# DMA transposes and a loop two to three tiles deep in the attention stages of an 8-core transformer layer

### Which function is being tuned?

```python
def attn(x, Wq, Wk, Wv, Wr):            # x: layernormed, [8, 4096, 1024]
    query = einsum('bsd,de->bse', x, Wq); key_ = ...Wk; value = ...Wv
    alpha = softmax(query * SCALE, axis=-1)
    global_query = sum(query * alpha, axis=1)
    p = global_query[:, None, :] * key_
    beta = softmax(p * SCALE, axis=-1)
    global_key = sum(p * beta, axis=1)
    u = global_key[:, None, :] * value
    return query + einsum('bsd,de->bse', u, Wr)

x = x + attn(layernorm(x), Wq, Wk, Wv, Wr)
x = x + ffn(layernorm(x), ...)          # 6 experts, top 2 of a sigmoid gate, and a shared branch
```

### What was edited?

It touches stages A, B and C; stage D's own code stays. The layernormed tiles of A and C, and Wv, are transposed by DMA from the SyncE queue, SBUF to SBUF, in place of 8 TensorE transposes and a copy out of PSUM for each. The freed PSUM gives three pairs of banks in place of two. The work of a tile is issued in pieces over several turns of the loop: in turn i TensorE multiplies tile i, VectorE and ScalarE do the maximum and exponentials of tile i-1, VectorE the products of tile i-2, and TensorE the column sum of tile i-3. In A, x has five buffers, and query plus x is formed before the exponentials. The two query sums share one bank by way of a [128, 3] operand with a zero column; the second row reaches its place by a small DMA. B waits once for all of SyncE's DMAs. C begins behind a barrier, as its buffers reuse B's memory, and its store of transposed tiles moves from ScalarE's queue to GpSimd's.

```diff
-        P = [psa(f"P{i}", [128, 512], F32) for i in range(4)] + [None, None]
-        ptb = psa("ptb", [128, 1024], BF16)
-        pg = psa("pg", [128, 8], F32)
+        P = [psa(f"P{i}", [128, 512], F32) for i in range(6)]
-        xb = [sba(f"xb{i}", [128, DM], F32) for i in range(3)]
+        xb = [sba(f"xb{i}", [128, DM], F32) for i in range(5)]
...
-            for c in range(NC_K):
-                E("t", lambda o, c=c, par=par: o.transpose(
-                    ptb[:, c*128:(c+1)*128], ln1_bf[par][:, c*128:(c+1)*128],
-                    ident[:]),
-                  reads=[lnk, "ident"], writes=["ptb"], tag=f"A_tr{i}_{c}")
-            E("s", lambda o, i=i: o.activation(
-                out=ln1T_v[:, :, i*128:(i+1)*128], in_=ptb_v,
-                func=AF.Identity, bias=0.0, scale=1.0),
-              reads=["ptb"], writes=[f"ln1T{i}"], tag=f"A_ev{i}")
+        def A_TRD(i):
+            E("y", lambda o, i=i: o.dma_start(
+                out=ln1T_v[:, :, i*128:(i+1)*128], in_=ln1_bf[i % 3][:],
+                transpose=True),
+              reads=[f"ln1_bf{i % 3}"], writes=[f"ln1T{i}"], dma=True,
+              tag=f"A_trd{i}")
...
             for i in range(NTA):
-                A_MM(i)
-                if i > 0:
-                    A_GQ(i - 1)
                 if i + 2 < NTA:
-                    A_LOAD(i + 2)
-                A_POST(i)
-                if i + 2 < NTA:
-                    A_TR(i + 2)
-            A_GQ(NTA - 1)
+                    A_LN(i + 2)
+                A_MM_ = MM16(i, "wA0", wA_v[0], "A")
+                if i >= 3:
+                    A_GQ(i - 3)
+                if i >= 1:
+                    A_P1(i - 1)
+                    A_EXP(i - 1)
+                if i >= 2:
+                    A_P2(i - 2)
+                if i + 3 < NTA:
+                    A_LDX(i + 3)
+                if i + 1 < NTA:
+                    A_TRD(i + 1)
...
+        ln1T_done = pl.queue_flush("y")
...
+        def B_WVTD(c_):
+            E("y", lambda o, c_=c_: o.dma_start(
+                out=wA_v[0][:, :, c_*128:(c_+1)*128],
+                in_=wA[2][:][:, c_*DM:(c_+1)*DM], transpose=True),
+              reads=["wA2"], writes=["wA0", "wvT"], dma=True,
+              tag=f"B_wvtd{c_}")
...
             for i in range(NT):
-                B_MM(i)
-                if i > 0 and 'g' in KB:
-                    B_GK(i - 1, extra=fold_evs)
-                if 'w' in KB and i % 4 == 3:
-                    B_WVT(i // 4)
-                if 'p' in KB:
-                    B_POST(i)
+                MM16(i, "wA1", wA_v[1], "B", lnread=False,
+                     extra=[ln1T_done])
+                if i >= 3 and 'g' in KB:
+                    B_GK(i - 3, extra=[fold_ev])
+                if i >= 1 and 'p' in KB:
+                    B_P1(i - 1)
+                    B_EXP(i - 1)
+                if i >= 2 and 'p' in KB:
+                    B_P2(i - 2)
+                if i % 4 == 0 and 'w' in KB:
+                    B_WVTD(i // 4)
...
+        def C_TRD(i):
+            E("y", lambda o, i=i: o.dma_start(
+                out=ln2st_v[:, :, (i % 8)*128:(i % 8 + 1)*128],
+                in_=ln2_bf[i % 2][:], transpose=True),
+              reads=[f"ln2_bf{i % 2}"], writes=[f"ln2st{i % 8}"], dma=True,
+              tag=f"C_trd{i}")
...
         if 'C' in PH:
+            C_LD(0)
             for i in range(NT):
-                C_LD(i)
-                C_MM(i)
-                if i > 0:
-                    C_TAIL1(i - 1)
-                if i > 1:
-                    C_TAIL2(i - 2)
-            C_TAIL1(NT - 1)
-            C_TAIL2(NT - 2)
-            C_TAIL2(NT - 1)
-
+                MM16(i, "wvr", wA_v[3], "C", lnread=False,
+                     extra=[ln1T_done])
+                if i >= 3:
+                    C_T2(i - 3)
+                if i >= 2:
+                    C_TRD(i - 2)
+                if i >= 1:
+                    C_T1(i - 1)
+                if i + 1 < NT:
+                    C_LD(i + 1)
```

More of the change, by code:

```diff
@@ L319, in build_program @@
         gb_row_bf = sb("gb_row_bf", [1, 8], BF16)
-        P = [psa(f"P{i}", [128, 512], F32) for i in range(4)] + [None, None]
-        ptb = psa("ptb", [128, 1024], BF16)
-        pg = psa("pg", [128, 8], F32)
+        P = [psa(f"P{i}", [128, 512], F32) for i in range(6)]
         es_a = ExitStack()
-        gqP = [es_a.enter_context(nc.psum_tensor(f"gqP{h}", [1, 512], F32))
-               for h in range(2)]
+        gqP = es_a.enter_context(nc.psum_tensor("gqP", [2, 512], F32))
         es_b = ExitStack()
@@ L334, in build_program @@
         ln1T = sba("ln1T", [128, NC_K * S], BF16)
-        wA = [sba(f"wA{i}", [128, NC_K * DM], BF16) for i in range(4)]
-        xb = [sba(f"xb{i}", [128, DM], F32) for i in range(3)]
-        qxst = sba2("qxst", [128, DM], F32)
-        qxld = sba2("qxld", [128, DM], F32)
-        ln1_bf = sba2("ln1_bf", [128, DM], BF16)
+        wA = [None] * 4
+        wA[0] = sba("wA0", [128, NC_K * DM], BF16)
+        wA[2] = sba("wA2", [128, NC_K * DM], BF16)
+        wA[3] = sba("wA3", [128, NC_K * DM], BF16)
+        xb = [sba(f"xb{i}", [128, DM], F32) for i in range(5)]
+        x1t = sba2("x1t", [128, DM], F32)
+        ln1_bf = [sba(f"ln1_bf{i}", [128, DM], BF16) for i in range(3)]
         expbuf = sba2("expbuf", [128, DM], BF16)
         wbuf = sba2("wbuf", [128, DM], BF16)
[L342 to L345, removed]
         gq_row_bf = sba("gq_row_bf", [1, DM], BF16)
@@ L348, in build_program @@
         gkf = sba("gkf", [128, 8], F32)
+        tmp2 = sba("tmp2", [2, 512], BF16)
         rZf = sba2("rZf", [128, 1], F32)
-        rZc = sba2("rZc", [128, 1], BF16)
+        rZc2 = sba2("rZc2", [128, 3], BF16)
+        wA[1] = es_b.enter_context(nc.sbuf_tensor("wA1", [128, NC_K * DM], BF16))
+        pbuf = [es_b.enter_context(nc.sbuf_tensor(f"pbuf{i}", [128, DM], F32))
+                for i in range(2)]
         ln1T_v = ln1T[:].rearrange("p (c t) -> p c t", c=NC_K)
         wA_v = [w[:].rearrange("p (c f) -> p c f", c=NC_K) for w in wA]
-        ln2st_v = ln2st[:].rearrange("p (c t) -> p c t", c=NC_K)
         gw_v = gw_bf[:].rearrange("p (c f) -> p c f", c=NC_K)
-        ptb_v = ptb[:].rearrange("p (c t) -> p c t", c=NC_K)
         E("y", lambda o: o.dma_start(out=ident[:], in_=ident_in),
@@ L367, in build_program @@
         E("v", lambda o: o.memset(ceps[:], 1e-5), writes=["ceps"])
+        E("v", lambda o: o.memset(rZc2[0][:], 0.0), writes=["rZc20i"])
+        E("v", lambda o: o.memset(rZc2[1][:], 0.0), writes=["rZc21i"])
         E("g", lambda o: o.dma_start(
@@ L374, in build_program @@
           reads=["bias_row"], writes=["gb_row_bf"], tag="gb_cast")
-        E("t", lambda o: o.matmul(pg[:, 0:8], ones_row[:], gb_row_bf[0:1, :],
+        E("t", lambda o: o.matmul(P[0][:, 0:8], ones_row[:], gb_row_bf[0:1, :],
                                   start=True, stop=True),
-          reads=["gb_row_bf", "ones_row"], writes=["pg"], tag="gb_mm")
-        E("v", lambda o: o.tensor_copy(out=bias_b[:], in_=pg[:, 0:8]),
-          reads=["pg"], writes=["bias_b"], tag="gb_ev")
+          reads=["gb_row_bf", "ones_row"], writes=["P0"], tag="gb_mm")
+        E("v", lambda o: o.tensor_copy(out=bias_b[:], in_=P[0][:, 0:8]),
+          reads=["P0"], writes=["bias_b"], tag="gb_ev")
         def wload(bufkey, dst, src, tag):
@@ L417, in build_program, with A_LDX, A_LN, MM16 @@
         NTA = min(KT, NT) if 'A' in PH else 0
-        def A_LOAD(i):
-            par = i % 2
-            xk = f"xb{i % 3}"
+        def A_LDX(i):
             E("y", lambda o, i=i: o.dma_start(
[L423 to L429, removed]
-            for c in range(NC_K):
-                E("t", lambda o, c=c, par=par: o.transpose(
-                    ptb[:, c*128:(c+1)*128], ln1_bf[par][:, c*128:(c+1)*128],
-                    ident[:]),
-                  reads=[lnk, "ident"], writes=["ptb"], tag=f"A_tr{i}_{c}")
-            E("s", lambda o, i=i: o.activation(
-                out=ln1T_v[:, :, i*128:(i+1)*128], in_=ptb_v,
-                func=AF.Identity, bias=0.0, scale=1.0),
-              reads=["ptb"], writes=[f"ln1T{i}"], tag=f"A_ev{i}")
-        def A_MM(i):
-            par = i % 2
-            pslot = par * 2
+                out=xb[i % 5][:], in_=x_in[i*128:(i+1)*128, :]),
+              writes=[f"xb{i % 5}"], dma=True, tag=f"A_ldx{i}")
+        def A_LN(i):
+            layernorm(i % 2, xb[i % 5], f"xb{i % 5}", ln1_bf[i % 3],
+                      f"ln1_bf{i % 3}", f"A{i}")
+        def A_TRD(i):
[4 more added lines that the diff above has]
+              tag=f"A_trd{i}")
+        def MM16(i, wkey, wv, ph, lnread=True, extra=()):
+            pslot = (i % 3) * 2
+            rd = [f"ln1T{i}", wkey] if lnread else [wkey]
             for h in range(2):
@@ L445, in A_MM, with A_P1 @@
                 for c in range(NC_K):
-                    E("t", lambda o, h=h, c=c, i=i, bnk=bnk: o.matmul(
```

(230 more changed lines are left out.)

17 lines of the change are left out of this document (5 added, 12 removed).

### Where does the old version spend its time?

How to read it: one execution, slowest core, us unless ns; L and a number is a source line. 1 busy time by engine, 2 the same in 40 slices (tenths; PEclk the granted TensorE clock), 3 DMA queues, 4 the chain that set the end, 5 groups by cost and what they waited for, 6 DMA issues and landing times.

```text
span 3658.0 us, 41591 instructions; the slowest of 8 cores (3632.1 to 3658.0 us)
## 1 busy us (share of the span) xinstructions
PE 2954.2 (81%) x13571; PEld 1310.2 (36%) x13571; DVE 1240.2 (34%) x2412; ACT 540.3 (15%) x934; POOL 23.1 (1%) x30
## 2 busy tenths in 40 slices
PE   3444567755545999899989998999899989998988
PEld 1121223322212444344434443444344434443433
DVE  3444466444444222222222222222222222223333
ACT  2233312122220011011101110111111101110100
POOL 0000000000000000000000000000000000000000
PEclk8777789877767999999999999999999999999999
DMA  7222200033329100500040004010410040003332
GB/s 144 81 71 80 75 24 1 23 106 113 105 103 164 32 24 24 92 24 24 24 93 24 24 24 92 24 35 24 82 35 24 26 90 24 24 24 115 115 115 93
DMA packets 121599, 222.93 MB, mean 61 GB/s; under 512 B 5682, under 2 KB 71218, under 8 KB 121394
## 3 DMA queue, kind: packets, MB, share of 16 engines
q1 hardware_dynamic: 72210, 109.09, 9.7%
q0 software_dynamic: 27040, 52.45, 8.8%
q10 hardware_dynamic: 22144, 58.73, 4.2%
HBM read 213.98 MB, written 58.72 MB: 75 GB/s over the span
## 4 chain that ended last, share of the span: by engine, by line
PE 63%; DMA 12%; DVE 12%; issue 9%; ACT 3%; DVEq 1%; ACTq 0%; SPq 0%; POOL 0%; POOLq 0%
PE P L875 22%; PE P L868 21%; PE P L901 18%; DMA wF<-ew2t 4%; DMA xb<-x 4%; DMA slab<-ln2t_cache 2%; DVE x1t L687 1%; DVE stats L395 1%; DMA wF<-ew3t 1%; DVE hb L885 1%; DVE mcol L596 1%; ACT ln2st L709 1%; DMA wF<-fc3t 1%; PE P L652 1%; ACT expbuf L483 1%
## 5 line engine op out<-in xcount | busy, mean ns | idle before, releaser
L868 PE MATMUL P<-slab,wF 128*128 128x512 bf16 x3584 | 863.5, 385 | 78.6 <-DMA wF<-ew1t 32.7
L875 PE MATMUL P<-slab,wF 128*128 128x512 bf16 x3584 | 860.6, 384 | 55.3 <-DMA wF<-ew2t 38.7
L901 PE MATMUL P<-wF,hb 128*128 128x512 bf16 x3584 | 784.0, 379 | 63.1 <-DVE hb L885 56.6
L885 DVE TENSOR_TENSOR hb<-h1s,P 128x512 bf16<-128x512 f32 x448 | 308.2, 688 | 1350.9 <-PE P L875 1350.9
L881 ACT ACTIVATE h1s<-P 128x512 f32<-128x512 f32 x448 | 267.5, 597 | 2240.5 <-PE P L868 2178.2
L868 PEld LDWEIGHTS P<-slab,wF 128*128 128x128 bf16 x3584 | 353.8, 99 | 517.0 <-issue 108.0
L875 PEld LDWEIGHTS P<-slab,wF 128*128 128x128 bf16 x3584 | 353.2, 99 | 490.4 <-issue 76.6
L901 PEld LDWEIGHTS P<-wF,hb 128*128 128x128 bf16 x3584 | 345.5, 98 | 501.5 <-issue 95.9
L908 DVE SCALAR_TENSOR_TENSOR y_sb<-P,ge_all,y_sb 128x512 bf16<-128x512 f32 x384 | 288.3, 751 | 433.9 <-PE P L901 433.9
L431 PE MATMUL ptb<-ident_sb,ln_bf 128*128 128x128 bf16 x256 | 32.0, 303 | 233.2 <-ACT ln_bf L411 230.8
L446 PE MATMUL P<-wA,ln1T 128*128 128x512 bf16 x512 | 169.2, 503 | 9.8 <-DMA wA<-wq 9.5
(11 more groups left out here) (97 smaller groups left out, 1074.3 us busy)
## 6 DMA issues: line engine op xcount, KB each, us to landing
slab<-ln2t_cache SPq DMA_DIRECT2D x56, 1024.0 KB, 5.3
xb<-x SPq DMA_DIRECT2D x32, 512.0 KB, 4.7
qx_cache<-qxst ACTq DMA_DIRECT2D x32, 512.0 KB, 4.6
qxld<-qx_cache SPq DMA_DIRECT2D x32, 512.0 KB, 4.7
x_cache<-x1t ACTq DMA_DIRECT2D x32, 512.0 KB, 4.6
x1ld<-x_cache SPq DMA_DIRECT2D x32, 512.0 KB, 5.2
out<-outt ACTq DMA_DIRECT2D x32, 512.0 KB, 5.2
wF<-ew1t POOLq DMA_DIRECT2D x6, 2048.0 KB, 14.5
```

The source lines that it names most:

```text
L868: E("t", lambda o, j=j, c=c, b1k=b1k, slv=slv, s1=s1: o.matmul(b1k[:], wF_v[s1][:, c, j*128:(j+1)*128], slv[:, c, :], start=(c == 0), stop ...
L875: E("t", lambda o, j=j, c=c, b3k=b3k, slv=slv, s3=s3: o.matmul(b3k[:], wF_v[s3][:, c, j*128:(j+1)*128], slv[:, c, :], start=(c == 0), stop ...
L885: E("v", lambda o, j=j, b3k=b3k: o.tensor_tensor(out=hb_v[:, j, :], in0=h1s[j % 2][:], in1=b3k[:], op=OP.mult), reads=[f"h1s{j % 2}", b3n] ...
L901: E("t", lambda o, j=j, tt=tt, h=h, bk=bk, s2=s2: o.matmul(bk[:], hb_v[:, j, tt*128:(tt+1)*128], wF_v[s2][:, j, h*512:(h+1)*512], start=(j ...
```

### How long did it take before?

| | |
|---|---|
| time, median of 3 runs | 3660.01 us (3655.84 to 3661.75) |
| profiled execution, its own time | 3659.54 us |
| its span on the slowest core | 3658.0 us |
| spans of the 8 cores | 3632.1 to 3658.0 us |
| TensorE (PE) busy | 2954.2 us, 81% |
| VectorE (DVE) busy | 1240.2 us, 34% |
| ScalarE (ACT) busy | 540.3 us, 15% |

### What did the forecast say?

The prediction took each tile's chain through several engines, not any engine's capacity, to bound stages A to C. Its terms, 100 + 57 + 91 - 25 = 223 us less, gave 3440 us, range 3370 to 3760.

### Faster or slower?

The edit saved 5.2% of the run time.

The changed kernel takes 3465.0 to 3474.3 us. The ratio to the kernel before is 0.948, with a 95% interval of 0.947 to 0.950: 191 us less. (In other executions one or both dies ran at a lower granted clock and the time was 3714 to 3899 us; the comparison leaves them out.)

The account below looks back on a forecast made before the run.

Parts of the forecast that it names:

- Stage A, forecast 10.7 us a tile: Stage A: layernorm, maximum and addition, and the load of x stay in series; 3.1 us less a tile, 100 us in all.
- Stage B, forecast 4.7 us a tile and 57 us in all: Stage B: the wait for the exponentials goes, leaving VectorE's 4.2 us and small gaps; 1.8 us less a tile.
- Stage C, forecast 8.8 us a tile and 91 us: Stage C: VectorE's wait of 91.5 us for the gate's matmul goes, from 11.8 us a tile.
- The 25 us for drains, the barrier and the emptying of the deeper loops: Between A and B, before C and at loop ends: an estimated 25 us lost against the gains.
- The way to the other side: A and C: a 256 KB DMA transpose holds the queue 14 us, about 19 us a tile, about 4000 us; slower: chance 0.25.
- stage D, forecast to stay: Stage D: its time was claimed to stay as it was, with no term in the sum.
- The clock, said to rise a little in A to C: Stages A to C: the clock, 0.75 to 0.89 before, may rise a little; no time was given for it.

### Why was the prediction right, and where its sum was off?

The main cause of the 191 us: VectorE runs its instructions in order and stood still in every tile for another engine or a DMA (in stage A 5.0 us for the load of x and 1.7 for the exponentials, in B 1.5 for the exponentials, in C 3.0 for the gate's matmul), and the deeper loop puts another tile's work where it stood. The deep loop alone, with the transposes left on TensorE, took 3372.65 us (ratio 0.919), while the DMA transposes alone, in the old loop, brought 1.5% (ratio 0.985), and the two together 5.2%. So, given the deep loop, the DMA transposes are no part of what makes the whole change fast: with them on TensorE stage A is 101 us shorter and the kernel 94. Of the 101, 84 are the slots that their second DMA a turn takes up (a helper, `Plan`, lets a DMA wait for the one 8 before it in its queue and for all that used its data), and 17 the start of the kernel. The deep loop was measured with its buffers, banks and store queue as one; how the gain divides among them is not shown.

Point by point:

- **Stage A, forecast 10.7 us a tile: right.** The prediction said that two DMAs a turn over 8 slots tie the load of x for tile i+3 to the work on tile i-1, so that layernorm (2.7), maximum and addition (3.0) and the load (5.0) stay in series. Measured 10.65 us a tile, from 14.0. The cause is shown: with 16 slots in place of 8 a tile took 7.6 us and stage A 83.8 us less, while B and the part with C moved by less than 1 us. (The load's 5.0 us show as 3.1 of idle time, since VectorE does the products of an earlier tile under it.) Of the 32 times 3.32 us = 106 that this is worth, stage A gave only 78.2. The statistics of its seventh tile began 9.5 us earlier than before (87.1 against 96.6 us), about half of what six or seven tiles are worth, as a DMA transpose held SyncE's queue for up to 17 us while the weights were loaded; and from the last tile's statistics to the end of the stage 34.2 us passed in place of 24.3, as the deeper loop drains longer.
- **Stage B, forecast 4.7 us a tile and 57 us in all: right.** Measured 4.6 us a tile, and 55.0 us. The wait of 1.5 us for the exponentials left, and VectorE is busy for 89% of the stage.
- **Stage C, forecast 8.8 us a tile and 91 us: the mis-sized term.** The wait for the gate's matmul did go, but 9.5 us a tile remained, from 11.6; by the tile that is worth 66 us in place of 91, and the part with C gave 56.1 us. The step that failed was to take VectorE's wait of 2.95 us a tile off the old tile time and call the rest fixed. Once VectorE came 2.9 us earlier to the gate, the gate's small exponential (0.19 us) came to stand on ScalarE behind the layernorm's pass over a whole tile (1.24 us), and VectorE's wait for it grew from 0.6 to 1.6 us: 11.6 - 2.95 + 1.0 is 9.7, against 9.5 measured. Issuing that exponential before the layernorm took the wait away, and a tile of C fell from 9.5 to 7.9 us. A wait taken away uncovers the next one on the same engine. In C either half of the change alone reached this same limit: 9.75 us a tile with DMA transposes in the old loop, 9.4 with TensorE transposes in the deep one.
- **The 25 us for drains, the barrier and the emptying of the deeper loops: too small.** Tile times alone are worth 106 + 57 + 66 = 229 us, and the three stages gave 189, so 40 us were lost at their starts and ends.
- **The way to the other side, a transpose that holds the queue for 14 us and makes the kernel take 4000 us: it did not come about in the steady part.** There a transpose holds SyncE for 1.2 to 1.8 us and lands 3.1 us after its issue in C, and 5.1 us in A, right behind a 512 KB load. VectorE, whose work and waits make up a tile's time, did not wait for it, but for a single time in C (2.5 us). At the start of the kernel, beside the weight loads, the second and third transpose did hold it for 14 and 17 us. The 14 of the prediction came from no row, so that this is near it is luck. Its range also ended at 3760, well short of the 4000 us of this way.

The forecast was 3440 us in a range of 3370 to 3760, a sum of 223 us less; measured were 3465.0 to 3474.3 us, and the span fell by 193.8. Against the forecast stage C's tile time brought 25 us too little and the starts and ends of the stages cost 15 too much; A's tile time brought 6 more, and stage D, forecast to stay, 4.5. The clock, said to rise a little in A to C, went from 0.75 to 0.76 in A, from 0.89 to 1.00 in B and from 0.76 to 0.75 in C.

With the DMA transposes alone, in the old loop, stage A grew by 24 us. That is its start: the third load of x stood in SyncE's queue behind two transposes that held it for 17.7 us, the fourth tile's statistics began 25.5 us later than before, and the last tile's 25.3.

### What carries over to other kernels?

Look at the waits of the in-order engine that does most of a tile's work, and count what of another tile can be issued where it stands; that is what a deeper loop is worth. Taking work off an engine that idles anyway is worth little once the loop is deep; in a shallow loop it pays where the work stands in the chain, as the transpose did in stage C (54 us) and not in A. When a change adds a DMA a turn to a queue whose DMAs the program hands out to a fixed number of slots, work out anew which earlier tile a load waits for: here the second DMA a turn cost 84 us. Before a wait is counted as gained in full, look at what stands on the other engines' queues at the time to which its engine moves up.

### What did the runs show of the hardware that was not expected?

A DMA transpose of 128x1024 bf16, SBUF to SBUF, landed 3.1 us after its issue in stage C, where the last load had been issued 4.2 us before it; that is 256 KB, against 4.7 us for a load of 512 KB in A. The changed kernel moved 81778 packets under 512 bytes where the kernel before moved 5682 and the deep loop with TensorE transposes 5746. The Trainium skill, page "VectorE: DVE Perf Modes", section "The three transpose paths", gives 1309 ns for one 128x128 bf16 block by DMA, which for eight in a row would be 10.5 us, an estimate; the trace of stage C shows that eight blocks in one instruction take less than a third of that, 3.1 us.

The time for which the issue of a transpose held the queue was 1.24 us in C, 1.7 in A right behind a load of x, 1.24 in A of the old loop, where the load stood 9 us ahead, and 14.05 and 17.44 beside the 2 MB weight loads. The amount of traffic alone does not order these: C moved 165 GB/s and A 121, by the windows of the changed kernel. In the stretch of the weight loads the issue of a plain load took 0.6 to 1.7 us in this kernel, and once 5.15 us in the one with TensorE transposes.

The granted clock rose in two places where TensorE's pauses became shorter. In the first its work did not change: stage A of the changed kernel, then of the one with 16 slots (columns: window, length, VectorE busy and count, granted clock, DMA share, GB/s):

```profile
99.00:360.00 261.00, 150.15 (x366) 0.76 0.43 121
```
```profile
99.00:290.00 191.00, 153.56 (x379) 0.89 0.60 170
```

In the second window TensorE's pauses were mostly waits for VectorE (61 us in all), so the higher clock came with the shorter tile and is not what shortened it. In B the clock went from 0.89 to 1.00, all of it at the upper level of 2.4 GHz, when TensorE's pause before a column sum fell from 2.0 to 0.7 us; the 64 transposes of Wv had left TensorE too. In C a tile went from 11.6 to 9.5 us and the clock stayed (0.76 and 0.75).
